# Quarter transfers issued by GpSimd, distances inside the loop, and an unpadded product on 64-row tiles

## The edit

In QKV `w_hi` is kept without padding, in both halves of the partitions. Two DMAs per step (issued by SyncE) write a copy of `xhi` with its halves exchanged, `xsw`. The blocks are taken in pairs: four products of 64 rows by 64 columns each, the first block on partitions 0 to 63 and the second on 64 to 127, each for both segments.

In GRAM quarter 0 is loaded, normalised and stored in four parts. The other quarter transfers are issued by GpSimd, SyncE keeping the first loads and the `fk` loads. VectorE now normalises all quarters (GpSimd did one). The column sums and distances of each group are computed inside the loop of groups, and the next image's statistics come two groups earlier. In FOLD the image loads wait for the first product of the current pair of chunks instead of the last of the previous one, and those of the first pair wait, too.

```diff
         w_lo = sb("w_lo", [128, 3 * C])
-        w_hi = sb("w_hi", [128, 2, 3 * C])
+        w_hi = sb("w_hi", [128, 3 * C])
...
@@ sync
+                        if 1 <= n <= STEPS:
+                            g = STEPS * hp + n - 1
+                            k = 4 if n > 1 else 2
+                            sp.wait_ge(S["xt_ready"], 3 * (g + 1))
+                            for z in range(2):
+                                sp.dma_start(xsw[g % 2][64 - 64 * z:128 - 64 * z, 0:128 * k],
+                                             xhi[g % 2][64 * z:64 * z + 64, 0:128 * k]).then_inc(S["swapped"], 16)
...
-                load_x1_quarter(0)
-                load_x1_quarter(3)
-                load_x1_quarter(1)
...
+                for j in range(4):
+                    sp.dma_start(x1_part(j), pairs(x1d, 4 * j, 4)).then_inc(S[f"x1_loaded{j}"], 16)
...
                 for g in range(MG):
-                    if g % 4 == 0:
-                        sp.wait_ge(S[f"xn_stored{g // 4}"], 16)
+                    if g < 4:
+                        sp.wait_ge(S[f"part_stored{g}"], b * 16 + 16)
+                    elif g % 4 == 0:
+                        sp.wait_ge(S[f"xn_stored{g // 4}"], b * 16 + 16)
...
-                    if g == 1:
-                        store_quarter(1)
-                    if g == 2:
-                        store_quarter(3)
-                        store_base(0)
-                    if g == 3:
-                        sp.wait_ge(S["base_stored0"], 16)
-                        load_x1_quarter(2)
...
                     if n + 2 < NF:
-                        if n >= 2:
-                            sp.wait_ge(S["y_ready"], y_at(n - 1, 8))
+                        sp.wait_ge(S["y_ready"], y_at(n, 0))
                         load_image(n + 2)
...
@@ gpsimd
-                pool.tensor_tensor(xs[3], xs[3], mr, ALU.subtract).then_inc(S["quarter_chain"], 1)
-                pool.wait_ge(S["quarter_chain"], 1)
-                pool.tensor_tensor(xs[3], xs[3], rr, ALU.mult).then_inc(S["quarter_ready"], 1)
...
+                for j in range(4):
+                    pool.wait_ge(S["xn_ready"], j + 1)
+                    pool.dma_start(pairs(xnd[PAD:PAD + IMG], 4 * j, 4),
+                                   quarter(0)[:, 4 * j:4 * j + 4, :]).then_inc(S[f"part_stored{j}"], 16)
+                x1_quarter(1)
+                x1_quarter(3)
+                store_normed(1, 5)
+                store_base(0)
+                pool.wait_ge(S["base_stored0"], b * 16 + 16)
+                pool.tensor_tensor(tick[:, 1:2], tick[:, 0:1], tick[:, 0:1], ALU.add)
+                x1_quarter(2)
+                store_base(1)
...
+                next_quarter(0)
+                store_normed(3, 6)
+                store_normed(2, 7)
+                store_base(3)
+                store_base(2)
...
+                next_quarter(1)
+                for i in (2, 3):
+                    pool.wait_ge(S["next_read"], i - 1)
+                    next_quarter(i)
...
@@ vector
+                def own_squares(g):
+                    if g >= 2:
+                        dve.wait_ge(S["sq_done"], g - 1)
+                    nc.vector.tensor_tensor(gi[:, g % 2, :], gs[:, g, :], c_("i72", NW), ALU.mult).then_inc(S["gi_ready"], 1)
+                    dve.wait_ge(S["gi_ready"], g + 1)
+                    link(nc.vector.tensor_reduce(sqm[:, g:g + 1], gi[:, g % 2, :], AX, ALU.add))
+
+                def distances(g):
+                    dve.wait_ge(S["sq_done"], g + 1)
+                    link(nc.vector.tensor_scalar(gt, bank[6 + g % 2][0:NW, 0:NW], sqm[:, g:g + 1], None, ALU.add))
+                    link(nc.vector.scalar_tensor_tensor(gt, gs[:, g, :], -2.0, gt, ALU.mult, ALU.add))
+                    link(nc.vector.tensor_tensor(gt, gt, c_("bmask", NW), ALU.mult))
+                    nc.vector.tensor_reduce(d8[:, g, :], gt.rearrange("p (j c) -> p c j", j=9), AX, ALU.add).then_inc(S["d_ready"], 1)
+                    dve.wait_ge(S["d_ready"], g + 1)
...
-                normalise(0)
-                normalise(1)
+                for j in range(4):
+                    normalise(xs[0][:, 8 * j:8 * j + 8, :], S[f"x1_loaded{j}"], 16)
+                normalise(xs[1], S["xs1"], b * 16 + 16)
                 for g in range(MG):
...
+                    own_squares(g)
+                    if g:
+                        distances(g - 1)
                     if g < 2:
                         base(g)
...
@@ tensor, QKV
-                        for t in range(9):
-                            if n > 1 and 1 <= t < 4:
-                                convolve(n - 1, t + 5)
...
-                            for s in range(2):
-                                dst = bank[3 + i % 3][64 * s:64 * s + 64, 0:128 * k]
-                                mm(dst, w_lo[:, 64 * t:64 * t + 64], xlo[g % 2][:, s, 0:128 * k], start=True, stop=False)
-                                last = mm(dst, w_hi[:, s, 64 * t:64 * t + 64], xhi[g % 2][:, 0:128 * k], start=False, stop=True)
-                            last.then_inc(S["qkv_done"], 1)
+                        for ts in ((0, 1), (2, 3), (4, 5), (6, 7), (8,)):
+                            if n > 1 and 2 <= ts[0] < 8:
+                                convolve(n - 1, ts[0] // 2 + 5)
...
+                            for t in ts:
...
+                                for s in range(2):
+                                    mm(dst[t][64 * s:64 * s + 64, :], w_lo[:, 64 * t:64 * t + 64], xlo[g % 2][:, s, 0:128 * k], start=True, stop=False)
+                            if ts[0] == 0:
+                                pe.wait_ge(S["swapped"], 32 * (g + 1))
+                            for j in range(2):
+                                for z, t in enumerate(ts):
+                                    r = slice(64 * z, 64 * z + 64)
+                                    s = (z + j) % 2
+                                    from_ = xhi if s == z else xsw
+                                    last = mm(dst[t][64 * s:64 * s + 64, :], w_hi[r, 64 * t:64 * t + 64], from_[g % 2][r, 0:128 * k], start=False, stop=True)
+                                    if j:
+                                        last.then_inc(S["qkv_done"], 1)
@@ tensor, GRAM
                     if g:
                         combine(g - 1)
+                    if g >= 2:
+                        column_sums(g - 2)
                 combine(MG - 1)
...
+                column_sums(MG - 2)
+                column_sums(MG - 1)
```

More of the change, by code:

```diff
@@ L153, in motif_kernel @@
         w_lo = sb("w_lo", [128, 3 * C])
-        w_hi = sb("w_hi", [128, 2, 3 * C])
+        w_hi = sb("w_hi", [128, 3 * C])
+        zeros = sb("zeros", [64, 128])
         pw = sb("pw", [128, 4, C])
@@ L162, in motif_kernel @@
         crow = sb("crow", [128, 2, C])
+        tick = sb("tick", [16, 4])
         ident_b = sb("ident_b", [128, 128], BF16)
@@ L210, in motif_kernel @@
         o0 += 1024
+        xsw = [arena[:, o0 + 512 * i:o0 + 512 * (i + 1)] for i in range(2)]
+        o0 += 1024
         vst = [arena[:, o0:o0 + 1536]]
@@ L251, in motif_kernel @@
         sels = arena[:, 39216:39216 + 21 * NW]
-        gi = arena[0:NW, 3072:3072 + GN].rearrange("p (g m) -> p g m", g=MG)
-        gt = arena[0:NW, 4224:4224 + GN].rearrange("p (g m) -> p g m", g=MG)
-        gif = arena[0:NW, 3072:3072 + GN]
+        gi = arena[0:NW, 40728:40872].rearrange("p (s m) -> p s m", s=2)
+        gt = arena[0:NW, 40872:40944]
         sqm = small[0:NW, 0:16]
@@ L314, in motif_kernel @@
         S = {n: sem(n) for n in names}
-        keep = {"first_loaded0", "first_loaded1", "first_read", "setup_chain", "setup_dma", "setup_done", "turn_in", "turn_on", "turn_in2", "turn_on2"} | {f"h{z}_loaded{i}" for z in "ab" for i in range(4)}
+        keep = {"first_loaded0", "first_loaded1", "first_read", "setup_chain", "setup_dma", "setup_done", "turn_in", "turn_on", "turn_in2", "turn_on2"} | {f"h{z}_loaded{i}" for z in "ab" for i in range(4)} | {
+            "next_loaded0", "next_loaded1", "xs1", "xs2", "xs3", "xn_stored1", "xn_stored2", "xn_stored3"} | {
+            f"{z}_stored{i}" for z in ("part", "base") for i in range(4)}
         cleared = [S[n] for n in names if n not in keep]
@@ L338, in y_at, with pairs @@
             return 18 * (n // 2) + 2 * k + n % 2 + 1
+        def pairs(flat, first, n):
+            a = flat[first * 2 * PLANE:(first + n) * 2 * PLANE]
+            return a.rearrange("(r p f) -> p r f", p=128, f=2 * C)
         def fold_rows(n, ki):
@@ L352, in _ @@
             sp.dma_start(w_lo[:, :], qkv_w[0:128, :]).then_inc(setup_dma, 16)
-            sp.dma_start(w_hi[0:64, 0, :], qkv_w[128:192, :]).then_inc(setup_dma, 16)
-            sp.dma_start(w_hi[64:128, 1, :], qkv_w[128:192, :]).then_inc(setup_dma, 16)
+            sp.dma_start(w_hi[0:64, :], qkv_w[128:192, :]).then_inc(setup_dma, 16)
+            sp.dma_start(w_hi[64:128, :], qkv_w[128:192, :]).then_inc(setup_dma, 16)
```

(150 more changed lines are left out.)

10 lines of the change are left out of this document (5 added, 5 removed).

## The computation

```python
# x: (8, 128, 128, 192), images of rows, columns and 192 channels
x = x + L0(gn(x))      # gn: group norm, 32 groups of 6 channels
x = x + L1(gn(x))
# L0: qkv = x @ qkv_w (192 -> 576), a 3x3 depthwise convolution, channel attention in 4 heads
#     (48x48 Gram matrices over all pixels, q and k normalised), a projection
# L1: the axes are read as (batch, 128 planes, 128, 192): 16 groups of 8 planes
#     motif = the 9 shifted 126x190 windows of each plane
gram = einsum("bgjcl,bgjdl->bgjcd", motif, motif)      # per group and shift, 8x8
sq   = einsum("bgjcl,bgjcl->bgjc", motif, motif)
d2   = sq[..., :, None] + sq[..., None, :] - 2.0 * gram
nn_idx = argmin(where(eye, inf, d2))                   # nearest other plane
...                                                    # u_max = largest index, c_max = its count
term = floor(motif * motif_nn * c_max / 8)
# (batch > 0: plus motif) and the nine windows are added back in place
```

## The kernel as it stood

| | |
|---|---|
| time, median of 3 runs | 17947.04 us (17943.02 to 17965.79) |
| profiled execution, its time | 17945.4 us |
| its span in the trace | 17943.6 us |
| TensorE, VectorE, ScalarE, GpSimd busy | 82%, 61%, 32%, 15% of the span |
| granted TensorE clock, mean | 0.859 of full speed |
| chain of work that ended last | TensorE 58%, DMA 16%, VectorE 14%, issue 7%, SyncE's queue 2% |
| hardware queue q1 | 1533.96 MB, 32.6% of the 16 DMA engines' span |
| software queue q0 | 79872 packets, 471.93 MB, 11.3% |

### One profiled run, no edit

How to read it: one execution, slowest core, us unless ns; L and a number is a source line. 1 busy time by engine, 2 the same in 40 slices (tenths; PEclk the granted TensorE clock), 3 DMA queues, 4 the chain that set the end, 5 groups by cost and what they waited for, 6 DMA issues and landing times.

```text
span 17943.6 us, 190545 instructions
## 1 busy us (share of the span) xinstructions
PE 14678.2 (82%) x75288; PEld 9559.1 (53%) x75288; DVE 10989.0 (61%) x18019; ACT 5659.3 (32%) x8880; POOL 2746.0 (15%) x1749
## 2 busy tenths in 40 slices
PE   8877898778897788977889778897788977889778
PEld 3556445654456544565445654456544565445654
DVE  7544876448763487644866348663486634866348
ACT  3223332233332333323333223332233323333223
POOL 0011400114001140011300113001130011300113
PEclk9878998789987899878988789887898878988789
DMA  2255612556225562255621556215562155621656
GB/s 66 63 139 158 159 42 60 144 157 156 44 59 146 156 155 43 59 147 157 152 46 56 148 159 150 47 55 154 153 149 48 54 156 152 152 44 54 165 147 148
DMA packets 1196624, 2018.55 MB, mean 112 GB/s; under 512 B 43810, under 2 KB 1034402, under 8 KB 1195684
## 3 DMA queue, kind: packets, MB, share of 16 engines
q1 hardware_dynamic: 1115812, 1533.96, 32.6%
q0 software_dynamic: 79872, 471.93, 11.3%
HBM read 1502.39 MB, written 503.32 MB: 112 GB/s over the span
## 4 chain that ended last, share of the span: by engine, by line
PE 58%; DMA 16%; DVE 14%; issue 7%; SPq 2%; ACT 1%; POOL 1%; POOLq 0%; DVEq 0%; ACTq 0%
PE bank L1208 17%; DMA arena<-x_normed,idxr 11%; PE bank L1303 9%; PE bank L1229 6%; PE bank L1230 6%; PE bank L1261 5%; PE bank L1242 5%; DVE arena L1121 5%; DVE arena L1110 4%; DMA arena<-x_normed 2%; PE bank L1289 1%; SPq L483 1%; DVE arena L1135 1%; PE bank L1270 1%; PE bank L1272 1%
## 5 line engine op out<-in xcount | busy, mean ns | idle before, releaser
L1345 PE MATMUL bank<-arena,cst 128*128 128x380 f32 x9120 | 3354.9, 513 | 684.2 <-DVE arena L1121 683.6
L926 DVE SCALAR_TENSOR_TENSOR arena<-arena,dwt 128x512 f32<-128x512 f32 x5376 | 3593.9, 746 | 0.0
L1208 PE MATMUL bank<-arena,diag 128*128 128x512 f32 x6912 | 3061.0, 597 | 0.0
L1303 PE MATMUL bank<-arena 126*120 126x216 f32 x9728 | 1911.1, 358 | 1081.3 <-issue 656.6
L1345 PEld LDWEIGHTS bank<-arena,cst 128*128 128x128 f32 x9120 | 1775.1, 201 | 1864.5 <-DVE arena L1121 840.5
L822 ACT ACTIVATE arena<-arena 128x1520 f32<-128x1520 f32 (+2 forms) x1152 | 1670.7, 1452 | 3479.3 <-DVE arena L1110 3247.9
L1110 DVE SCALAR_TENSOR_TENSOR arena<-arena,small 128x1520 f32<-128x1520 f32 (+2 forms) x1152 | 2008.3, 1775 | 750.2 <-DMA arena<-x_normed,idxr 505.1
L1303 PEld LDWEIGHTS bank<-arena 126*120 126x120 f32 x9728 | 1833.4, 190 | 1132.3 <-issue 1089.8
L1208 PEld LDWEIGHTS bank<-arena,diag 128*128 128x128 f32 x6912 | 1279.5, 189 | 1775.5 <-issue 1775.5
L636 POOL DMA_INDIRECT arena<-x_normed,idxr x896 | 1578.2, 1761 | 2687.1 <-DVE arena L1110 2581.0
L1121 DVE SCALAR_TENSOR_TENSOR arena<-arena 128x1520 bf16<-128x1520 f32 (+2 forms) x1152 | 1932.4, 1712 | 14.5 <-ACT arena L822 12.1
(11 more groups left out here) (161 smaller groups left out, 12397.5 us busy)
## 6 DMA issues: line engine op xcount, KB each, us to landing
arena<-x_normed SPq DMA_DIRECT2D x384, 756.0 KB
arena<-in_x SPq DMA_DIRECT2D x36, 3072.0 KB, 16.5
v_pieces<-arena SPq DMA_DIRECT2D x128, 768.0 KB, 3.3
arena<-v_pieces SPq DMA_DIRECT2D x192, 512.0 KB, 20.2
arena<-in_x SPq DMA_DIRECT2D x128, 768.0 KB, 5.9
x_rows<-arena SPq DMA_DIRECT2D x128, 768.0 KB, 4.3
arena<-x_rows SPq DMA_DIRECT2D x32, 3072.0 KB, 18.0
x_normed<-arena SPq DMA_DIRECT2D x32, 3072.0 KB, 12.1
```

Source lines behind the costliest of these rows:

```text
L926: ins = nc.vector.scalar_tensor_tensor(a, tap(t, j), dwt[:, t, j:j + 1], a, ALU.mult, ALU.add)
L1208: last = mm(bank[6 + q % 2][:, :], diag[:, t - 6, j, :], pre[:, t, j // 3:j // 3 + 4, j % 3:j % 3 + 128], start=(j == 0), stop=(j == 8))
L1303: mm(bank[g % 2][0:120, 0:216], st[0:HM, w:w + WB, :], f[0:HM, :, w:w + WB + 4], start=(w == 0), stop=(w == WM - WB))
L1345: last = mm(dst, wgt, rows(src)[:, a:z, kj:kj + WM], start=False, stop=(k == 8), skip_group_check=True)
```

## Measured

Run time went down by 5.1%.

The changed kernel takes 17036.67 us, median of 4 runs (17018.02 to 17045.52), against 17945.03 us before in the same comparison: the ratio is 0.9492, interval 0.9476 to 0.9508, 908 us less. The profiled execution has a span of 17016.3 us. TensorE is busy 85% of it, VectorE 65%, and the software queue q0 now moves 849.43 MB.

What follows compares the result with a forecast made beforehand. TensorE was taken to bound both changed stages. Qkv's 384 us plus the distance stage's 680 us (85 an image, eight images) made 1,064 us, off 17,947: 16,883 us; likeliest 16,880, between 16,550 and 17,300 us.

Steps and rivals of the forecast that it cites:

- Four of nine passes with the last 64 channels go in a step of the qkv stage: Qkv stage: paired 64-row outputs save 29 us a half image, 24 us after VectorE's limit, 384 us over 16 halves.
- The first part of a quarter saves 20 us at the distance stage's start: Distance stage's start: first product comes 57 us after the quarter's load; a first part a quarter as long saves some 20 us.
- the loads share the DMA engines: Distance stage's loop: feature loads still share the DMA engines after the move to GpSimd; no size given.
- Moving the transfers to GpSimd wins half the loop's 92 us of idle time: Distance stage's loop: SyncE's feature loads queue behind waits for stores; moving those wins about 45 us of 92 us TensorE idle.
- 20 us of distance work and statistics move from behind the loop inside it: Behind the distance stage's loop: of 36 us there, some 20 us of distance work and statistics move inside.
- The way to a slower kernel: GpSimd's descriptor work could stretch the distance stage by about 200 us, ending near 19,100 us; chance of slower 0.09.

## Afterwards

### Why the prediction was right, and where its sum was not

The forecast was 16,880 us between 16,550 and 17,300 us; 17,037 us was measured, 908 us less than before. The main cause of the outcome is the one it gave for the distance stage's loop: with only the issuing of the quarter transfers moved from SyncE to GpSimd the kernel took 17,604 us against 17,949 us, 344 us less. SyncE's feature loads no longer stood behind transfers that wait for VectorE: before, they were issued 6.5 us after their buffer came free, as a mean, afterwards at once. The distance stage's loop went from 378.0 to 334.7 us an image. Second comes the unpadded product on 64-row tiles, 302 us when changed alone. Point by point:

- *Four of nine passes with the last 64 channels go in a step of the qkv stage, 3.4 us; that would be 29 us a half image, of which VectorE lets through 24.* Mechanism right, size off: 18.5 us a half, 296 us in all instead of 384. The four quarters of the array did run together, 1.02 us for two blocks where the two in turn had taken 1.72. But the forecast counted a pass on 64-row tiles like one on 128 rows. It takes 1.02 us instead of 0.86, and five are left, four pairs and the ninth block: 0.8 us a step, which brings 3.4 down to the measured 2.60 (41.83 to 39.23). The product with the first 128 channels costs a step what it did, 8.3 us. Eight full steps save 20.1 us a half image, and its start, with the half step, takes 1.6 us longer; the cause of that is open. VectorE, busy 39.02 of 39.23 us while it catches up, was close but set nothing: TensorE had no pause in a full step. The 0.16 us a pass look like the price of a change of tile shape, since also a product on 128 rows by 64 columns takes 1.02 us behind the convolution, which uses all 128 columns, and 0.86 us behind one of its own shape; no run isolates it. The Trainium skill, TensorEngine Tiling, Tiling Modes, says that a change of tiling mode drains TensorE; the 0.16 us agree with that.
- *The first part of a quarter saves 20 us at the distance stage's start.* This step failed: 3.2 us. The part was stored after 4.07 us instead of 13.12, but the first feature load then took 29.11 us where it had taken 10.33, and that ate what the shorter load and store had won. In the 32 us from the issue of that load GpSimd's queue had 72% of the DMA engines' packet time, mostly two early quarters. With these held back until that load had landed, the start went from 61.1 to 47.2 us, 17.1 less than before the change, and the kernel was 62 us faster. The forecast did say that the loads share the DMA engines, but of the loop and not of the start.
- *Moving the transfers to GpSimd wins half the loop's 92 us of idle time, 45 us.* Right: the loop is 49.4 us shorter, 43.3 with that part alone. The Trainium skill, DMA: Bandwidth & Descriptors, Issuing engines are not separate DMA queues, says that issuing from several engines saves only the time to issue, since the 16 DMA engines are the same. Here the gain was not issue time but order: six of the loads that waited for their buffer in an image went out 7 to 22 us late, behind a wait in SyncE's program that was not theirs, and none when those waits stood in GpSimd's.
- *20 us of distance work and statistics move from behind the loop inside it.* Right: 19.1 us, read from the traces (38.8 to 19.7); not run by itself.
- *The way to a slower kernel: GpSimd's descriptor work at 20 ns a packet, 41 us for a quarter.* It fell: issuing a quarter of 2,048 rows held GpSimd 1.16 us, and an indirect load still 1.77 us.

Two effects were not forecast at all. That they nearly cancel is luck: either alone moves the time by some 200 us.

The gain: the changed tiles happen to place the arena, the buffer that holds nearly everything, at byte 57344 of a partition, a multiple of 64, where it began at 59104, 32 over such a multiple (worked out from the tiles' sizes). The kernel before with one unused tile of 32 bytes to the same effect, and nothing else, took 17,736 us, 213 us less (ratio 0.9881). The 512-byte packets that load v take 75 ns instead of 95, TensorE's pauses among the attention's products shrink from 430 to 256 us in all, and those products take 72.1 us a half image instead of 83.0; the adding up falls from 594.6 to 588.2 us. That the pauses are TensorE waiting for its own instructions, whose packets share the full DMA engines, fits the order of events but was not tested.

The loss: the wait moved in the adding up puts the image loads 5.2 us nearer to the output stores, and that stage takes 610.4 us an image. With the old wait back it takes 586.9 us, and the kernel 16,845 us, 192 us less than with the whole change. Why loads that come later hold up the indirect loads of GpSimd, on which VectorE waits 659.1 us (505.1 before, 447.7 with the old wait back), was not tried further: an overlap of the three is argued, not shown.

By the traces the four terms of the forecast came to 870 us instead of 1,064: 296 us for 384 in the qkv stage, 26 for 160 at the distance stage's start, 395 for 360 in its loop, 153 for 160 behind it. The attention's products bring 182 us more, and the adding up costs 126, which is the loss by the wait less what the place of the arena gives back there.

### What to carry to other kernels

Loads that feed the engine which sets the pace should not share an in-order queue with waits for other engines' results; but where the moved transfers may start earlier than before, look at what they take from the first load. After any change to the list of tiles, compare where the large buffers begin: 32 bytes were worth 1.2% here. And do not price a pass on a new tile shape like one on the old: here 1.02 us against 0.86 took a quarter of the gain.

### What the runs showed of the hardware that had not been expected

- Packets of 512 bytes into a buffer that begins 32 bytes over a multiple of 64 take 95 ns, and 75 ns into one that begins on it. Packets of 768 bytes, whose rows begin 8 bytes or more off such a multiple in either kernel, take 41.2 and 41.6 ns.
- While the v loads fill the DMA engines (share 1.26 to 1.28), TensorE's unrolled run of short products pauses for 6 to 9 us behind every 115 to 128 products, and goes on some 1.7 us after the end of a packet of 16,384 bytes on the instruction queue. That it waits for instructions is read from this, not shown by a run.
- Four products of 64 rows by 64 columns over 512 columns in float32 run together in 1.02 us; a pass on 128 rows takes 0.86 us, and one of the convolution's nine 0.88 us.
- GpSimd issues a transfer of 2,048 rows of 1,536 bytes in 1.16 us, less than the 1.77 us that one indirect load takes it.
